# Gated cross-attention block: key-by-query scores, block by block, with unsplit probabilities times values, and the first feed-forward chunks for one batch at a time

**Profile.** How to read it: one execution, slowest core, us unless ns; L and a number is a source line. 1 busy time by engine, 2 the same in 40 slices (tenths; PEclk the granted TensorE clock), 3 DMA queues, 4 the chain that set the end, 5 groups by cost and what they waited for, 6 DMA issues and landing times.

```text
span 489.4 us, 6687 instructions
## 1 busy us (share of the span) xinstructions
PE 446.1 (91%) x2492; PEld 380.0 (78%) x2492; DVE 266.8 (55%) x481; ACT 365.7 (75%) x545; POOL 227.4 (46%) x131
## 2 busy tenths in 40 slices
PE   4996998988999979999989999979768999999897
PEld 4975886877887868888878888867657888888675
DVE  4545534666665665566666556667754534542523
ACT  5419978899986888877898968897529999999200
POOL 0001023656842656643485544392418565865530
PEclk9997997999999998999999999999999999999989
DMA  7881061250530260160170060160315989783302
GB/s 225 280 169 36 1 193 32 100 175 1 172 71 1 77 199 1 52 191 0 45 232 16 2 194 0 66 190 5 129 31 181 230 269 264 243 195 136 129 2 86
DMA packets 14320, 56.53 MB, mean 116 GB/s; under 512 B 2000, under 2 KB 4048, under 8 KB 14288
## 3 DMA queue, kind: packets, MB, share of 16 engines
q1 hardware_dynamic: 12272, 45.10, 30.4%
q10 hardware_dynamic: 2016, 11.01, 7.3%
HBM read 44.04 MB, written 12.06 MB: 115 GB/s over the span
## 4 chain that ended last, share of the span: by engine, by line
PE 62%; ACT 13%; DMA 8%; DVE 6%; issue 4%; POOL 3%; SPq 2%; ACTq 0%; DVEq 0%; POOLq 0%
PE bank L366 19%; PE bank L368 18%; PE bank L367 18%; PE bank L457 7%; ACT code_in L553 5%; DMA wq_raw<-in_wq_t 4%; ACT prob L613 3%; DMA ffn_weights<-scale_in 2%; ACT probT_hi L600 1%; POOL scale_in L788 1%; POOL wf_lo L803 1%; DMA wo_raw<-in_wo_t 1%; DVE probT_lo L741 1%; SPq L314 1%; DMA ctx_raw<-in_ctx_t 1%
## 5 line engine op out<-in xcount | busy, mean ns | idle before, releaser
L553 ACT ACTIVATE code_in<-code_in 128x1536 f32<-128x1536 f32 (+1 forms) x112 | 166.0, 1486 | 1.0
L809 POOL TENSOR_TENSOR prob<-prob,rinv 128x768 f32<-128x768 f32 x64 | 93.7, 1467 | 72.2 <-DVE rinv L727 72.0
L741 DVE TENSOR_TENSOR probT_lo<-bank,probT_hi 128x384 fp32r<-128x384 f32 x128 | 65.0, 549 | 34.3 <-ACT probT_hi L600 34.3
L457 PE MATMUL bank<-ident,prob 128*128 128x128 f32 x384 | 55.9, 281 | 16.5 <-DVE probT_lo L741 15.6
L600 ACT CAST probT_hi<-bank 128x384 fp32r<-128x384 f32 x128 | 54.8, 483 | 20.2 <-PE bank L457 20.2
L803 POOL TENSOR_TENSOR wf_lo<-wf_raw,wf_hi 128x1536 fp32r<-128x1536 f32 x14 | 49.6, 3541 | 41.7 <-ACT wf_hi L578 41.7
L788 POOL TENSOR_TENSOR scale_in<-code_in,scale_in 128x1536 f32<-128x1536 f32 x14 | 50.1, 3579 | 34.4 <-ACT code_in L553 34.4
L733 DVE TENSOR_REDUCE negmax<-bank 128x1 f32<-128x768 f32 x64 | 60.9, 951 | 3.1 <-PE bank L368 2.7
L613 ACT ACTIVATE prob<-bank,negmax 128x768 f32<-128x768 f32 x64 | 58.0, 906 | 4.3 <-DVE negmax L733 3.9
L457 PEld LDWEIGHTS bank<-ident,prob 128*128 128x128 f32 x384 | 42.3, 141 | 23.5 <-issue 17.5
L366 PE MATMUL bank<-probT_hi,v 128*96 128x256 f32 x192 | 56.6, 295 | 1.1 <-DVE probT_lo L741 1.1
(11 more groups left out here) (99 smaller groups left out, 930.4 us busy)
## 6 DMA issues: line engine op xcount, KB each, us to landing
code_in<-in_codes SPq DMA_DIRECT2D x14, 768.0 KB, 5.6
scale_in<-in_absmax SPq DMA_DIRECT2D x28, 384.0 KB, 5.7
ffn_weights<-scale_in SPq DMA_DIRECT2D x14, 768.0 KB, 4.0
wf_raw<-ffn_weights ACTq DMA_DIRECT2D x14, 768.0 KB, 4.9
wq_raw<-in_wq_t SPq DMA_DIRECT2D x16, 192.0 KB, 2.4
wo_raw<-in_wo_t SPq DMA_DIRECT2D x4, 768.0 KB, 5.4
ctx_raw<-in_ctx_t SPq DMA_DIRECT2D x8, 256.0 KB, 4.9
wkv_raw<-in_wkv_t SPq DMA_DIRECT2D x4, 384.0 KB, 4.2
```

The costliest lines, as they stand in the source:

```text
L457: mm = pe.transpose(bank[:, 4 + k, bass.ts(j, P)], prob[:, t % 3, bass.ts(3 * k + j, P)], ident[:, :])
L553: act.activation(src.bitcast(F32), src if j == 0 else src.bitcast(F32), ACT.Prelu, bias=bias, scale=scale, alpha=alpha).then_inc(bent, 1)
L741: dve.tensor_tensor(lo, src, f32(hi), ALU.subtract).then_inc(pt_lo, 1)
L809: pool.tensor_tensor(prob[:, (it - 1) % 3, :], prob[:, (it - 1) % 3, :], rinv[:, it - 1:it].to_broadcast([P, KEYS]), ALU.mult).then_inc(no ...
```

**Old kernel.**

| | before |
|---|---|
| median of 3 runs | 492.97 us (492.59 to 495.35) |
| profiled execution | 491.32 us, span 489.4 us |
| PE busy | 446.1 us (91%) |
| ACT busy | 365.7 us (75%) |
| DVE busy | 266.8 us (55%) |
| POOL busy | 227.4 us (46%) |
| PE busy in 100 to 350 us of the span | 232.9 of 250 us |
| PE busy in 350 to 370 us | 13.97 of 20 us |
| granted TensorE clock, mean | 0.979 of full speed |
| exponential of 128 x 768 on ACT | 906 ns each |
| maximum of 128 x 768 on DVE | 951 ns each |

**Computes.**

```python
B, Q, D, CTX, H, KV, HD, M = 2, 256, 512, 512, 16, 4, 96, 1792
hidden = concatenate([context, layernorm(x)], axis=1)
q = layernorm(x) @ Wq.T                    # 16 heads
k, v = hidden @ Wk.T, hidden @ Wv.T        # 4 heads, each shared by 4 query heads
attn = softmax(q k^T / sqrt(96))           # 256 x 768 per batch and head
x = x + tanh(g_xattn) * ((attn v) @ Wo.T)
W = NF4_CODE[codes] * absmax               # gate, up and down
h = silu(layernorm(x) @ Wg.T) * (layernorm(x) @ Wu.T)
x = x + tanh(g_ffn) * (h @ Wd.T)
```

**Patch.** Attention goes batch by batch in 16 blocks (batch, key head, two query heads), each in three positions of two key tiles. Scores are made with the keys on the partitions and 512 columns of queries, so that no transposes are needed. The maximum of each query row is found ahead of time from a one-pass product (`leading_scores`, high parts only) and VectorE; a DMA turns it into a 97th row of the queries, against a 97th row of ones in the keys. The exponential writes the probabilities in float32 and they meet unsplit float32 values, with a column of ones that yields the sums. The sums' reciprocals go through two DMA turns and memory, and GpSimd scales the output. Queries are projected per batch, 256 columns at a time, three units of 128 rows per group. The feed-forward does its first six chunks for batch 0, then the same six for batch 1, then the rest for both; the weights' rest is computed on VectorE. Loads and stores of codes, scales, weights and output weights are issued from ScalarE's queue, the small turns from SyncE's. Of the 112 dequantisation steps 12 lie in the lead, 80 in attention and 20 in the feed-forward.

```diff
-TILES = H * RT
+TILES = 4
+BLOCKS = KV * B * 2
+KC = 3
+NCH = BLOCKS * KC
+RING, LAG = 4, 2
 FW = 3 * D
 OC = G * HD // P
+GROUPS = B * KV
+PERIOD = 2 * KC
+NQ = GROUPS * OC
+QU = KV * OC
+WQ_RING = 4
...
+AHEAD = 6
+STAGES = [(m, (b,)) for b in range(B) for m in range(AHEAD)] + [(m, (0, 1)) for m in range(AHEAD, MT)]
+LAST_OF = {m: t for t, (m, _) in enumerate(STAGES)}
+FIRST_OF = {m: t for t, (m, _) in reversed(list(enumerate(STAGES)))}
+NS = len(STAGES)
+POSITIONS = NCH + NS
+MAX_AT = {0: (0, 1), 1: (2, 3), 2: ()}
...
+ATT_STEPS = [2, 1, 2] * 16 + [1] * AHEAD + [2] * 7
...
+WF_LOAD = [max(DONE_AT[m] + 4, NCH // B + LAG + 1 if m < 2 else NCH - 1 if m < 4 else NCH if m < AHEAD else
+               NCH + LAST_OF[m - AHEAD] + 2) for m in range(MT)]
+WF_SPLIT = [at + 2 if m >= AHEAD else NCH + m - 2 if m >= 2 else NCH - 8 + 3 * m for m, at in enumerate(WF_LOAD)]
+WO_LOAD = [0] + [PERIOD * (n - 1) + 14 - (n + 1 == GROUPS) for n in range(1, GROUPS)]
+WO_SPLIT = [at + 1 for at in WO_LOAD]
...
+        def load_wf(on, m):
+            if m < 2:
+                on.wait_ge(pv_done, NCH // B)
+            elif m < AHEAD:
+                on.wait_ge(pv_done if m >= 4 else st_done, NCH)
+            else:
+                on.wait_ge(y_done, LAST_OF[m - AHEAD] + 1)
+            on.wait_ge(w_stored[m % 2], 16 * (m // 2 + 1))
+            on.dma_start(wf_raw[:, m % AHEAD, 1, :], weights[m]).then_inc(wf_in[m], 16)
...
+            def put_row(n):
+
+                sp.wait_ge(max_done, TILES * (n + 1))
+                sp.dma_start(f32(queries(n, qT[0], slice(HD, HD + 1))), f32(negmax[:, n % 2, :])).then_inc(row_in[n % 2], 16)
+
+            def take_sums(n):
+
+                sp.wait_ge(o_copied, n + 1)
+                if n >= 2:
+                    sp.wait_ge(rden_done, n - 1)
+                sp.dma_start(den[:, n % 2, :], oS[HD:HD + 1, n % 2, :]).then_inc(den_in[n % 2], 16)
+
+            def spread_reciprocals(n):
+                sp.wait_ge(rden_done, n + 1)
+                if n >= 2:
+                    sp.wait_ge(rB_in[n % 2], 16 * (n // 2))
+                sp.dma_start(sums[n % 2].rearrange("(p i) -> p i", i=TILES), rden[:, n % 2, :]
+                             ).then_inc(sums_out[n % 2], 16)
+                if n >= 2:
+                    sp.wait_ge(o_normed, normed_to(n - 2))
+                sp.wait_ge(sums_out[n % 2], 16 * (n // 2 + 1))
+                sp.dma_start(rB[:, n % 2, :], sums[n % 2:n % 2 + 1].to_broadcast([HD, 512])).then_inc(rB_in[n % 2], 16)
+
+            def move_last_head(n):
+                sp.wait_ge(o_normed, normed_to(n))
+                for c in range(OC):
+                    sp.dma_start(oP[HD:P, c, :], o3[bass.ts(c, P - HD), :]).then_inc(o3_moved, 16)
...
+            def leading_scores(n, t):
+
+                b, g, _ = block_of(n)
+                if n == 0 and t == 0:
+                    bank_free(4, NU)
+                    bank_free(5, NU)
+                    pe.wait_ge(unit_out, len(UNITS))
+                elif n % 2 == 0 and t == 0:
+                    pe.wait_ge(item_out, ITEM["q", OC * (n // 2) + OC - 1] + 1)
+                if TILES * n + t:
+                    pe.wait_ge(max_done, TILES * n + t)
+                q = queries(n, qT[0], slice(0, HD)).rearrange("d (p t) -> d p t", t=TILES)[:, :, t]
+                for o, keys in ((bank[:, 4, :], slice(0, 512)), (bank[:, 5, 0:KEYS - 512], slice(512, KEYS))):
+                    mm = pe.matmul(o, q, kT[b][0][0:HD, g, keys], start=True, stop=True)
+                mm.then_inc(mx_done, 1)
+
+            def scores(k):
+
+                n, c = divmod(k, KC)
+                b, g, _ = block_of(n)
+                if k < 2:
+                    bank_free(2 * k, NU)
+                    bank_free(2 * k + 1, NU)
                 else:
...
+                    pe.wait_ge(exp_done, k - 1)
+                if n == 0 and c == 0:
+                    pe.wait_ge(ones_done, 2 * B)
+                for a in range(2):
+                    o, keys = bank[:, 2 * (k % 2) + a, :], bass.ts(2 * c + a, P)
+                    pe.matmul(o, kT[b][0][0:HD, g, keys], queries(n, qT[1], slice(0, HD)), start=True, stop=False)
+                    pe.matmul(o, kT[b][1][0:HD, g, keys], queries(n, qT[0], slice(0, HD)), start=False, stop=False)
+                    if c == 0 and a == 0:
+                        pe.wait_ge(row_in[n % 2], 16 * (n // 2 + 1))
+                    mm = pe.matmul(o, kT[b][0][:, g, keys], queries(n, qT[0], ALL), start=False, stop=True)
+                mm.then_inc(st_done, 1)
+
+            def values(k):
+                n, c = divmod(k, KC)
+                b, g, _ = block_of(n)
+                if c == 0:
+                    if n:
+                        pe.wait_ge(o_copied, n)
                     else:
...
+                        bank_free(6, NU)
+                pe.wait_ge(exp_done, k + 1)
+                for a in range(2):
+                    t = 2 * c + a
+                    mm = pe.matmul(bank[0:HD + 1, 6, :], v[b][:, t, g, :], prob[:, k % RING, a, :], start=t == 0,
+                                   stop=t == KT - 1)
+                mm.then_inc(pv_done, 1)
...
-            def transposes(t):
-                pe.wait_ge(norm_done, t + 1)
-                for k in range(2):
-                    n = 2 * t + k
-                    if n >= 2:
-                        pe.wait_ge(pt_lo, n - 1)
-                    for j in range(3):
-                        mm = pe.transpose(bank[:, 4 + k, bass.ts(j, P)],
-                                          prob[:, t % 3, bass.ts(3 * k + j, P)], ident[:, :])
-                    mm.then_inc(tr_done, 1)
-
-            def values(p):
-
-                h, r = tile_at(2 * p)
-                b, kv = r // 2, h // G
-                if p:
-                    pe.wait_ge(o_lo, pieces_before(p))
-                for j in range(KT):
-                    if j % 3 == 0:
-                        pe.wait_ge(pt_lo, 2 * (2 * p + 1) + j // 3 + 1)
-                    tile = b * KT + j
-                    mm = three(bank[0:HD, 6, 0:2 * P], [v[:, tile, kv, 0:HD], v[:, tile, kv, HD:2 * HD]],
-                               both(probT, ALL, p % 2, j, ALL), j == 0, j == KT - 1)
-                mm.then_inc(pv_done, 1)
...
+            for t, (kind, i, o) in enumerate(LEAD_UNITS):
+                leading_scores(0, t)
+                bank_free(o, len(UNITS) + t)
+                fill(kind, i, bank[:, o, :]).then_inc(unit_done, 1)
+
+            for k in range(POSITIONS):
+                t = k - NCH
+                following = k // KC + 1
+                tiles = MAX_AT[k % KC] if following < BLOCKS else ()
+                if t < 0:
+                    scores(k)
+                elif t == 0:
+                    for late in range(NCH - LAG, NCH):
+                        values(late)
+                if t >= 0:
+                    gate_up(t)
+                items(k, 0)
+                if tiles:
+                    leading_scores(following, tiles[0])
+                if 0 <= k - LAG < NCH - LAG:
+                    values(k - LAG)
+                if tiles:
+                    leading_scores(following, tiles[1])
+                items(k, 1)
+                items(k, 2)
+                if t >= 1:
+                    down(t - 1)
+            down(NS - 1)
...
+            for k in range(POSITIONS):
+                t = k - NCH
+                if t < 0:
+                    act.wait_ge(st_done, k + 1)
+                    if k >= RING:
+                        act.wait_ge(pv_done, k - RING + 1)
+                    act.activation(prob[:, k % RING], bank[:, bass.ts(k % 2, 2), :], ACT.Exp, scale=SCALE
+                                   ).then_inc(exp_done, 1)
+                else:
+                    act.wait_ge(g_done, t + 1)
+                    if t >= 2:
+                        act.wait_ge(h_done, t - 1)
+                    act.activation(sg[:, t % 2, cols_of(t)], bank[:, 4 + t % 2, cols_of(t)], ACT.Silu
+                                   ).then_inc(sg_done, 1)
+                for i in range(MT):
+                    if k == DONE_AT[i] + 2:
+                        store_chunk(act, i)
+                        if i + HELD < MT:
+                            load_codes(act, i + HELD)
+                    if k == DONE_AT[i] + 4 and i + 2 < MT:
+                        load_scales(act, i + 2)
+                for q in range(WQ_RING + 2, NQ):
+                    if k == Q_AT.get(q - WQ_RING, -1) + 1:
+                        load_wq(act, q)
+                for n in range(GROUPS):
+                    if k == WO_LOAD[n]:
+                        load_wo(act, n)
+                for m in range(MT):
+                    if k == WF_LOAD[m]:
+                        load_wf(act, m)
+                n = at_block(k, SPLIT_AT)
+                if n is not None and n % 2:
+                    round_output(n // 2)
+                for q in range(OC + 1, NQ):
+                    if k == Q_AT[q] - 1:
```

(195 more changed lines are left out.)

809 lines of the change are left out of this document (308 added, 501 removed).

**Outcome.** Slower: a run takes 10.6% more time than it did.

The changed kernel takes 546.82 us (541.44 to 547.95, 4 runs) beside 492.83 us before: ratio 1.106, interval 1.098 to 1.114. Its profiled execution has a span of 544.3 us. It is slower by 54 us; the forecast was 463 us.

A forecast was written before the change was run, and what follows sets the result against it. The prediction took the kernel as bound by TensorE where the change acts; its terms, -12 -6 -6 -5 +2 = -27 us, gave 466, lowered to 463 us, 8 in 10 between 443 and 482.

The forecast's parts named there:

- TensorE's work, -12 us: Whole kernel: transposes (-43), probability-value matmuls (-69) and query projection (-10) against unsplit float32 matmuls (+88) and leading scores (+22).
- Waits in attention: Attention: the old 15.6 us of waits goes, about 10 us is given back for ScalarE's load; -6 in the sum.
- the 15.6 us for the probability split: Attention before the change: the transposes' wait for the probability split, 15.6 us, forecast to go.
- weights held ready: 350 to 370 us, TensorE idle 6 us: first weights held ready and batch 0 starting while batch 1 finishes, -5 us.
- stages in close succession: Feed-forward: six first chunks in close succession may add 2 us.
- The lead, -6 us: Start: of 13 us waits for context and key splits, 6 taken back; only one batch's context, no split of values.
- The last 3 us, from 466 to 463: Lead: the new sequence was said to have less to wait for than the sum assumes, so 463 instead of 466.
- The strongest way to the other side: Attention: maxima and sums' trips arrive late, TensorE waits 2.5 us more in each of 16 blocks, 505 us; slower overall 0.08.

**Why the prediction was wrong.**

The forecast was 463 us and faster; the change made the kernel slower, 546.8 against 492.8 us.

**Main cause.** In attention TensorE waits for small splits of the query weights. The change has them made one position ahead of their use, on ScalarE and GpSimd, behind waits that they don't need. In the longest of eleven such waits (9.4 us) these were a load of the output weights (8.4 us in the chain of waits), its two splits (1.5 and 3.4 us) and a dequantisation product (3.4 us); in some of the shorter ones it was the return of the softmax sums or the split of the output. With only these splits moved, most of them three or four positions ahead of their use, the same computation took 514.1 us: 33 of the 54 us came back, the 33.5 us of waits for them disappeared, and the first feed-forward matmul started at 358.7 us, against 391.4 with the change and 358.8 before it.

**Second cause.** At the start of the feed-forward the one-batch stages stall. The sums of the last block travel to the partitions, to memory and back and are followed by moves of the fourth head; ScalarE waits for that ahead of the weight rounding which the stages need. With the early splits, taking the round trip out altogether brought 514.1 to 503.2 us. Taking it out of GpSimd's wait only, with the splits where the change has them, brought nothing that can be told (541.3 us): the longest wait for query weights stayed, at 10.1 us, behind the output weights' load, and SyncE's queue still held the moves.

**The terms of the sum.**

- TensorE's work, -12 us: about right, as far as busy times can show it. An unsplit float32 matmul of 512 columns was estimated at 0.92 us from four passes; the trace has two records for each, 0.43 us from start to start, so 0.87 us. In the kernel with the early splits TensorE is busy 440.5 us in all, against 446.1 before, at a lower clock (0.95 against 0.98). By the Trainium skill, FP8 and Floating Point Precision, TensorE Precision Notes, true float32 takes four passes through the array; the trace agrees, 0.87 us against 0.23 us for a single pass.
- Waits in attention: this is the step that failed. About 10 us were put down in place of the 15.6 us for the probability split, from a balance of how long ScalarE and TensorE are busy in each position. Measured were 50 us without work on TensorE, where the old kernel had 20. Of them 33.5 us are the waits for query weights, and most of the rest the 12.2 us for VectorE's maxima, which the sum didn't have either. ScalarE's load was itself harmless: with dequantisation steps of an eighth the kernel still took 542.7 us, and ScalarE's exponentials waited 84.8 us for TensorE. What holds a product up is what stands ahead of it in its engine's program and waits for something else, and I had gone through the programs for how long each piece takes, and not for what it waits for.
- The start of the feed-forward, -5 us for weights held ready and +2 us for stages in close succession: wrong. From the first feed-forward matmul to the end the kernel took 130.6 us before and 152.9 us with the change. About 8.3 us of that is output projection that the new order put behind this point (36 matmuls at 0.23 us); the other 14 us stand against the -3 of the sum. Weights are rounded behind ScalarE's wait for the last block's output (9.6 us).
- The lead, -6 us: wrong, +3 us. The last 3 us, from 466 to 463, were taken off for the lead too, with no row behind them. Waits of 8.6 us for the first context split and 9.9 us for the split rows took the place of the old ones.
- The clock was not in the sum. The granted clock in attention fell from 0.99 to 0.93, with stretches at half around and behind the long stalls; with the waits for query weights gone it was 0.97. So the stalls are paid for twice: TensorE's busy time in attention came down by only 4 us (256.8 to 253.1).
- The strongest way to the other side named the turns of the maxima and of the sums, at 505 us. The turn of the maxima cost 0.3 us in the changed kernel, and 6.2 us with the early splits. The sums cost about 11 us, measured with the early splits in place. The main cause, the place of the query-weight splits, was in neither, though the sums' return was one of the things that they stood behind.

Bulk traffic makes it worse: with the loads of codes and scales after the second chunk cut to an eighth the kernel took 530.0 us.

**What stays open.** With the early splits and no round trips the kernel still took 10 us more than before the change (503.2 us). In its trace the first feed-forward matmul starts at 356.0 us (358.8 before), and from there it takes 145.3 us to the end (130.6 before), of which about 8.3 us is the output projection that moved there. So, by work, about 3 us of the loss lie in the lead, 2 to 3 in attention and 6 in the feed-forward; it wasn't parted further. Nor does any run take out the 12.2 us of waits for VectorE's maxima, or tell whether the distance or the order of the query-weight splits gave the 33 us. Putting the last output's split two stages later, with all trips in place, moved the waits (21.6 to 14.9 us in sum) but not the time beyond its interval (512.2 us).

**What to carry to other kernels.**

Where engines run their programs in order, go through each engine's list for what every piece waits for, and ask for each product that TensorE needs soon what stands ahead of it: here a 1.2 us split behind an unrelated 8.4 us load, and what followed that load, made TensorE wait 9.4 us. Make such products as early as their buffers allow, ahead of everything that waits for a DMA. When two waits run in parallel, taking one away may show nothing; read the chain of waits for both before choosing the experiment, and cut a dependency on all queues that carry it.

**What the runs showed of the hardware.**

A long stall is followed by matmuls at half speed here. The timeline of TensorE in the changed kernel after 7.8 us without work, and, after the first matmuls, at full speed again:

```profile
421.35 0.79 PE L426 MATMUL bank<-wf,hT_hi 128*128 128x512 f32 x1 [7.82 <-DVE hT_lo L878]
421.94 0.63 PE L427 MATMUL bank<-wf,hT_hi 128*128 128x512 f32 x1
422.36 0.63 PE L428 MATMUL bank<-wf,hT_lo 128*128 128x512 f32 x1
...
429.65 0.40 PE L426 MATMUL bank<-wf,hT_hi 128*128 128x512 f32 x1
429.89 0.40 PE L427 MATMUL bank<-wf,hT_hi 128*128 128x512 f32 x1
```

0.42 us from start to start, and 0.24 us later: the two levels, 1.2 and 2.4 GHz. The granted clock of 400 to 405 and of 420 to 425 us is 0.50, each behind a stall (4.7 and 7.8 us).

A transfer of 2 KB, the store of the reciprocals, took 1.4 to 7.2 us from issue to landing (median 1.7), and the 192 KB load back 2.7 to 8.1 us (median 4.3), while the other queue moved 768 KB transfers. With the codes and scales cut to an eighth they took 1.4 to 7.0 and 2.8 to 5.8 us.

A VectorE copy of 128 x 256 in SBUF took 0.29 us with GpSimd idle and 3.62 us beside a GpSimd product of 3.5 us. From the timeline of DVE in the kernel with the early splits:

```profile
396.26 0.29 DVE L877 CAST hT_hi<-hid 128x256 fp32r<-128x256 f32 x1
...
403.11 3.62 DVE L877 CAST hT_hi<-hid 128x256 fp32r<-128x256 f32 x1
```

And from that of POOL:

```profile
403.11 3.48 POOL L903 TENSOR_TENSOR scale_in<-code_in,scale_in 128x1536 f32<-128x1536 f32 x1
```

Both start at 403.11 us and end within 0.15 us of each other. By the Trainium skill, SBUF — State Buffer, section "SBUF: two separate sides", VectorE in a two-port mode, or with two inputs in SBUF, and GpSimd contend for a shared pair of ports, which the one that starts first holds for its whole instruction; these rows agree. The copy stands on the way from the gate to the down projection, so I estimate from these rows (3.62 - 0.29) that such a product holds that way up by about 3 us where it falls together with the copy.
